# Maximum rows of an eight-core decoder layer moved by SBUF transfers instead of TensorE, with the score pass one tile further ahead

### What does this kernel compute?

```python
# x: (2, 512, 128); 16 query heads and 4 key heads of 64; all fp32
x = x + attn(layernorm(x), Wq, Wk, Wv, Wo)
#   attn: q, k rotated by rope; scores = q k^T / 8 + slope_h * (j - i); softmax over keys; @ v; @ Wo
x = x + xattn(layernorm(x), ctx (2, 32, 96), mask, W_q, W_k, W_v, W_o, b_o)   # 8 heads of 64
x = x + ffn(layernorm(x), ...)   # a second small attention, then a gated choice of 1 of 8 experts (128 -> 512 -> 128)
```

### Which lines change?

For heads 1 to 15 the four "m" matmuls and ScalarE's copy go; SP sends `mneg` into row 96 of `qaux` as 128 pieces of 16 bytes (the four maxima of one partition lie side by side). So query 4p + t now sits in partition p and column t, and "sq" reads its weights with a stride of four elements. Head 0 keeps the old way. `AHEAD` goes from 2 to 3. SP's issues follow PLAN, and the nine small constants are spread over heads 6 to 14. What SP issues behind the loop over PLAN, the loads of `w1`, `w2` and `w_msa`, keeps its place behind that loop, which now ends with head 15's row and the last constant.

```diff
-AHEAD = 2
+AHEAD = 3
 LATE = 2
-M_AT = 3
+ROWS_PE = 1
+LATER_AT = 6
...
                 plan.append(("sq", taken // QT, taken % QT))
+                if taken % QT == QT - 1:
+                    plan.append(("m", taken // QT))
                 taken += 1
-            if t == M_AT and v + 1 < H:
-                plan.append(("m", v + 1))
...
+            def maximum_row(n):
+
+                sp.wait_ge(a_mx, QT * n + QT)
+                sp.dma_start(qaux[MROW:MROW + 1, n % SLOTS].bitcast(F32).rearrange("o (q t) -> o q t", t=QT),
+                             mneg[:, n % 2].bitcast(F32)).then_inc(a_mdma[n % 2], 16)
...
-            score_operands(0)
...
-            for g in range(2, KV):
-                position_rows(g)
-                for p in range(2):
-                    score_operands(job_of(g, p))
+            later = [(lncols, ln_cols), (wproj, w_proj), (splitc, split_cols), (gatew, gate_w), (wmv, w_mv)]
+            later += [(dst, src.partition_broadcast(P)) for dst, src in ((box, bo_x), (gateb, gate_b), (eid, expert_id), (mask8, mask))]
+            for e in PLAN:
+                if e[0] == "hi" and JOBS[e[1]][0] == "q":
+                    high_operands(e[1])
+                elif e[0] == "lo" and JOBS[e[1]][0] == "q":
+                    low_operands(e[1])
+                    if e[1] == job_of(1, 0):
+                        sp.dma_start(wos[:], wo_att).then_inc(s_wo, 16)
+                elif e[0] == "m" and e[1] >= ROWS_PE:
+                    maximum_row(e[1])
+                elif e in (("st", G - 1, QT - 1), ("st", 2 * G - 1, QT - 1)):
+                    position_rows(e[1] // G + 2)
+                elif e[0] == "st" and e[2] == 1 and LATER_AT <= e[1] < LATER_AT + len(later):
+                    dst, src = later[e[1] - LATER_AT]
+                    sp.dma_start(dst[:], src).then_inc(s_later, 16)
             sp.wait_ge(a_whi, 2)
             sp.wait_ge(a_wlo, 2)
...
-                    nc.tensor.matmul(MAXB[t % 2][:], qaux[0:MROW, u, t * P:(t + 1) * P], khaux[0:MROW, g],
+                    nc.tensor.matmul(MAXB[t % 2][:], qaux[0:MROW, u].rearrange("k (q t) -> k t q", t=QT)[:, t], khaux[0:MROW, g],
...
-                elif kind == "m":
+                elif kind == "m" and e[1] < ROWS_PE:
...
-                        pe.wait_ge(a_mrow, n + 1)
+                        if n < ROWS_PE:
+                            pe.wait_ge(a_mrow, n + 1)
+                        else:
+                            pe.wait_ge(a_mdma[n % 2], 16 * len(range(n, ROWS_PE - 1, -2)))
...
-                elif kind == "m":
+                elif kind == "m" and e[1] < ROWS_PE:
```

More of the change, by code:

```diff
@@ L315, in decoder_kernel @@
         a_sq, a_mx, a_m, a_mrow = sem("a_sq"), sem("a_mx"), sem("a_m"), sem("a_mrow")
+        a_mdma = [sem(f"a_mdma{n}") for n in range(2)]
         a_st, a_exp, a_psum = sem("a_st"), sem("a_exp"), sem("a_psum")
@@ L392, in position_rows, with high_operands @@
                 sp.dma_start(qaux[AUX:AUX + 4, G * s:G * s + G].bitcast(F32), auxr[4 * g:4 * g + 4]).then_inc(a_qaux[s], 16)
-            def score_operands(i):
+            def maximum_row(n):
+                sp.wait_ge(a_mx, QT * n + QT)
+                sp.dma_start(qaux[MROW:MROW + 1, n % SLOTS].bitcast(F32).rearrange("o (q t) -> o q t", t=QT),
+                             mneg[:, n % 2].bitcast(F32)).then_inc(a_mdma[n % 2], 16)
+            def high_operands(i):
                 g, p = JOBS[i][1:]
@@ L404, in score_operands, with low_operands @@
                             sp.dma_start(dst[0:HD, u].bitcast(F32), qhi[half, i % 2].bitcast(F32)).then_inc(a_qh[i] if dst is qaux else a_q[i], 16)
+            def low_operands(i):
+                g, p = JOBS[i][1:]
                 sp.wait_ge(a_lo[i], 1)
@@ L564, in attention @@
                         mb, done = ROWB, a_den
-                        pe.wait_ge(a_mrow, H)
+                        pe.wait_ge(a_mrow, ROWS_PE)
                         if p == PAIRS - 1:
@@ L1175, in attention @@
                     nc.scalar.copy(vst[:, 2 * e[1]:2 * e[1] + 2].rearrange("p t g d -> p (t g d)"), MISC[b][:]).then_inc(a_mfree[b], 1)
-                elif kind == "m":
+                elif kind == "m" and e[1] < ROWS_PE:
                     n = e[1]
                     act.wait_ge(a_m, n + 1)
-                    nc.scalar.copy(qaux[MROW:MROW + 1, n % SLOTS], ROWB[0:1, :]).then_inc(a_mrow, 1)
+                    nc.scalar.copy(qaux[MROW:MROW + 1, n % SLOTS].rearrange("o (q t) -> o t q", t=QT),
+                                   ROWB[0:1, :].rearrange("o (t q) -> o t q", t=QT)).then_inc(a_mrow, 1)
                 elif kind == "st":
```

### What did one profiled run look like?

How to read it: one execution, slowest core, us unless ns; L and a number is a source line. 1 busy time by engine, 2 the same in 40 slices (tenths; PEclk the granted TensorE clock), 3 DMA queues, 4 the chain that set the end, 5 groups by cost and what they waited for, 6 DMA issues and landing times. The chain is left out here.

```text
span 209.5 us, 3514 instructions; the slowest of 8 cores (205.9 to 209.5 us)
## 1 busy us (share of the span) xinstructions
PE 193.5 (92%) x1293; PEld 125.7 (60%) x1293; DVE 149.6 (71%) x272; ACT 118.0 (56%) x208; POOL 103.1 (49%) x86
## 2 busy tenths in 40 slices
PE   7599989999999999999999999997899899987994
PEld 7467768745544546536464455575886444466993
DVE  3369946686989989979979978477967886026324
ACT  2258796897989676696466564441315376850020
POOL 7233566659476785774957654908030970001000
PEclk9958995999999999999999999999999999999999
DMA  5983265525404350510699900000000000000000
GB/s 93 249 222 73 57 150 116 136 61 120 21 0 105 75 125 6 119 31 7 147 239 305 325 38 0 0 3 0 0 3 0 3 0 0 3 0 3 0 2 13
DMA packets 8189, 14.94 MB, mean 71 GB/s; under 512 B 1931, under 2 KB 3083, under 8 KB 8012
## 3 DMA queue, kind: packets, MB, share of 16 engines
q1 hardware_dynamic: 8172, 14.72, 29.3%
HBM read 8.36 MB, written 0.07 MB: 40 GB/s over the span
## 5 line engine op out<-in xcount | busy, mean ns | idle before, releaser
L1185 ACT ACTIVATE probs<-bank 128x512 f32<-128x512 f32 x64 | 38.1, 599 | 21.8 <-PE bank L547 20.9
L906 DVE TENSOR_REDUCE mneg<-bank 128x1 fp32r<-128x512 f32 x64 | 42.2, 673 | 10.9 <-PE bank L518 10.7
L1300 POOL TENSOR_TENSOR psums<-psums,probs 128x512 f32<-128x512 f32 x32 | 43.4, 1358 | 11.5 <-ACT probs L1185 10.1
L546 PE MATMUL bank<-qaux,khaux 97*128 97x512 f32 x64 | 29.9, 467 | 2.0 <-ACT probs L1185 1.2
L554 PE MATMUL bank<-probs,vst 128*64 128x512 f32 x128 | 30.8, 604 | 0.0
L608 PE MATMUL bank<-onesb 128*128 128x128 bf16 x360 | 26.3, 233 | 1.2 <-DVE onesb L816 1.1
L1300 POOL TENSOR_TENSOR psums<-probs 128x512 f32<-128x512 f32 x16 | 20.4, 1276 | 13.2 <-ACT probs L1185 13.2
L518 PE MATMUL bank<-khaux,qaux 96*128 96x512 f32 x64 | 26.5, 422 | 0.4 <-DVE mneg L906 0.3
L547 PE MATMUL bank<-qfull,klohi 128*128 128x512 f32 x64 | 26.0, 406 | 0.0
L608 PEld LDWEIGHTS bank<-onesb 128*128 128x128 bf16 x360 | 23.6, 106 | 3.2 <-DVE onesb L816 1.1
L546 PEld LDWEIGHTS bank<-qaux,khaux 97*128 97x128 f32 x64 | 12.5, 195 | 20.4 <-issue 14.9
(11 more groups left out here) (194 smaller groups left out, 327.8 us busy)
## 6 DMA issues: line engine op xcount, KB each, us to landing
qfull<-qhi SPq DMA_DIRECT2D x16, 128.0 KB, 2.4
qfull<-qlo SPq DMA_DIRECT2D x16, 128.0 KB, 2.4
warena<-in_w SPq DMA_DIRECT2D x2, 1024.0 KB, 9.6
w2s<-in_w SPq DMA_DIRECT2D x1, 2048.0 KB, 17.2
qaux<-qhi SPq DMA_DIRECT2D x15, 128.0 KB, 2.3
cossin<-in_cos_sin SPq DMA_DIRECT2D x1, 512.0 KB, 7.3
warena<-in_rest_w SPq DMA_DIRECT2D x1, 512.0 KB, 9.1
prepw<-in_prep_w SPq DMA_DIRECT2D x1, 512.0 KB, 10.6
```

What stands on the lines that cost most here:

```text
L546: nc.tensor.matmul(STB[t % 2][:], khaux[0:MROW + 1, g, keys], qaux[0:MROW + 1, u], start=True, stop=False)
L906: nc.vector.tensor_reduce(mneg[:, n % 2, t:t + 1], MAXB[t % 2][:], AX.X, ALU.max, negate=True).then_inc(a_mx, 1)
L1185: nc.scalar.activation(probs[:, n % 4, t], STB[t % 2][:], ACT.Exp, scale=HD ** -0.5).then_inc(a_exp, 1)
L1300: ins = nc.gpsimd.tensor_tensor(sums, probs[:, n % 4, 0] if t == 1 else sums, probs[:, n % 4, t], ALU.add)
```

### How long did it take before?

| what | value |
| --- | --- |
| time, median of 3 (lowest, highest) | 210.59 us (210.2, 210.83) |
| the profiled execution: time; span of its slowest core | 211.35 us; 209.5 us |
| spans of the eight cores | 205.9 to 209.5 us |
| busy share of the span: TensorE, VectorE, ScalarE, GpSimd | 92%, 71%, 56%, 49% |
| SBUF transfer of a 64-partition operand (`qaux<-qhi`), issue to landing | 2.3 us |
| loads of late weights, issue to landing: `warena` (2 x 1 MB), `w2s` (2 MB), `w_msa` (0.5 MB) | 9.6, 17.2, 17.9 us |

### What was predicted before the run?

The prediction took TensorE to set the pace in the first attention, with VectorE close behind. From 210.6 us it took 4.5 us saved and added 0.3 us of waiting: 206.4 us, range 203.8 to 210.0 us.

### What happened to the run time?

Run time went up by 1.6%.

The changed kernel takes 214.49 us (213.44 to 214.72), against 210.71 us for the kernel before on the same chip: a ratio of the means of 1.0164, with an interval from 1.0113 to 1.0214. By that ratio it is slower by 3.5 us, where 206.4 us was forecast.

A forecast was written before the change was run, and what follows sets the result against it.

The forecast's parts named there:

- just fit: Behind the first attention: w_msa lands about 132 us, and GpSimd's 5.0 us idle ahead of rstd absorbs a 3 us delay.
- its way to the slower side: Loads issued some 5 us later or landing slower delay the second stage 4 to 5 us: 213 us; slower's chance 0.13.
- Head 15's reductions were put at 114 us: End of the first attention's last head: reductions, ended at 121 us before, may end at 114 us, then late weights go.
- 132 us was forecast: Late weights: w_msa lands 17.9 us after the reductions that may end at 114 us, at about 132 us.
- The gain: First attention: fifteen heads lose identity matmuls, at most 6.5 us off TensorE; two thirds counted on, 4.5 us.
- a flat third: First attention: new TensorE waits for VectorE's reductions leave two thirds of the at most 6.5 us, 4.5 us.
- 0.3 us was allowed for the first two heads: First two heads: SP's queue is busy with operands, so 0.3 us of waiting for the row's transfer was added.
- hidden as forecast: Row transfer: released about four slots or 7 us ahead of use; an operand transfer lands 2.3 us after issue.

### Why was the prediction wrong?

**The direction failed on one step: that the late weights "just fit".** The main cause of the slowdown is that the loads of w1, w2 and w_msa, 4.5 MB, are issued behind the last head's row, and the last of them, w_msa, lands too late for GpSimd, which waits for it before it works on the mask. With the change kept whole but these loads spread over heads 4 to 13, the kernel took 209.43 us (ratio to the kernel before 0.9921, interval 0.9886 to 0.9956), where the changed kernel has 1.0164; the difference, 0.0243 x 210.7, is 5.1 us. The other way round, the kernel before with nothing but these loads held back until the last maxima took 212.74 us (ratio 1.0091, 1.0053 to 1.0128). The mechanism was named in the prediction, as its way to the slower side, at 213 us; it was taken for the less likely case because three of its terms were too small:

- Head 15's reductions were put at 114 us; on the slowest core the last ended at 117.87 + 0.68 = 118.55 us. On the slowest core of the kernel before it had ended at 121.0 us, so it came 2.5 us earlier and not 7 us.
- Issue was taken as immediate. SyncE then issued the row, the mask, both halves of w1 and w2 first, and w_msa went out at 121.94 us, 3.4 us later.
- Landing took 18.3 us where 17.9 us was used. Together w_msa freed GpSimd at 140.3 us; 132 us was forecast.

GpSimd's first mask operation reads the mask alone, which by the page had landed 5.6 us after its issue at 119.10 us. It waited for w_msa because the kernel counts the nine constants and w_msa on one semaphore, `s_later`, and GpSimd waits there for all ten. A semaphore of its own for w_msa was not run.

From there the chain is short. rstd started 5.0 us after the last residual update began, where it had been 1.3 us: 3.7 us lost. TensorE stood idle for 4.16 us, and behind that the granted clock fell to the lower level, 1.2 GHz of 2.4: the score products of the second stage took 2.08 us for four where they had taken 1.13 us, with a mean clock of 0.84 from 138 to 160 us. The other 1.9 us of the 5.6 us (75.2 less 69.6) by which the part behind the first attention grew fall into this stretch: from the first reduction of the third attention to the end it is 46.6 to 46.7 us on every core of both kernels. On two cores where rstd came only 1.8 and 2.0 us later than before the granted clock did not fall behind the wait, and this part grew by 1.8 and 2.0 us. ScalarE's wait of 6.5 us for w2 cost nothing there: its next operation of the second stage, at 144.41 us, had TensorE to wait for (1.51 us idle). The Trainium skill, TensorE: Matmul & The Clock Gate, section "What's actually happening", says that the throttled clock is the default and that activity releases it; this trace agrees, with the idle 4.16 us ahead of the low stretch.

**The gain was mis-sized: 4.5 us was forecast, 0.5 us came** (113.3 to 112.8 us on cores that kept their clock). Three things are to be seen in the starts of every fourth score matmul on core 3, which give the us per head (head 15 up to its last one):

```
head      0    1-5    6-10   11-14   15     sum
before  6.86  33.82  33.37   24.17  5.21  103.43
after   7.63  32.62  34.05   23.30  5.24  102.84
```

First, a head's four identity matmuls cost 0.24 us and not 0.43 us. The 0.43 us was the busy time, in which pipelined instructions overlap; the timeline has 0.24 us from the first of them to the next matmul. So at most 15 x 0.24 = 3.6 us could come back. Where TensorE sets the pace it did come: 1.20 us over heads 1 to 5, 0.87 us over heads 11 to 14.

Second, heads 6 to 10, where rotary work for later heads and the finishing of earlier pairs (`onorm`) meet on VectorE, gave nothing and lost 0.68 us. That new waits for reductions would eat part of the saving was forecast, as a flat third; in these heads such waits, together with the strided loads below, took more than the whole 5 x 0.24 = 1.2 us. The timeline of core 3 before the change, VectorE first and then two weight loads of TensorE's score pass (PEld):

```profile
89.85 0.69 DVE L906 TENSOR_REDUCE mneg<-bank 128x1 fp32r<-128x512 f32 x1 [1.21 <-PE bank L518]
90.45 0.68 DVE L870 TENSOR_TENSOR rope_c<-bank,cossin 128x512 f32<-128x512 f32 x1
91.05 1.13 DVE L926 TENSOR_TENSOR onorm<-otsb,rden 128x512 f32<-128x512 f32 x1
...
95.01 1.28 DVE L906 TENSOR_REDUCE mneg<-bank 128x1 fp32r<-128x512 f32 x2
...
94.54 0.19 PEld L518 LDWEIGHTS bank<-khaux,qaux 96*128 96x128 f32 x1 [0.21 <-DVE mneg L906]
95.74 0.19 PEld L518 LDWEIGHTS bank<-khaux,qaux 96*128 96x128 f32 x1 [0.37 <-DVE mneg L906]
```

and the same stretch of core 3's timeline after it:

```profile
89.65 0.69 DVE L924 TENSOR_REDUCE mneg<-bank 128x1 fp32r<-128x512 f32 x1 [1.22 <-PE bank L533]
90.26 0.68 DVE L888 TENSOR_TENSOR rope_c<-bank,cossin 128x512 f32<-128x512 f32 x1
90.86 1.13 DVE L944 TENSOR_TENSOR onorm<-otsb,rden 128x512 f32<-128x512 f32 x1
...
94.79 1.27 DVE L924 TENSOR_REDUCE mneg<-bank 128x1 fp32r<-128x512 f32 x2
...
94.32 0.31 PEld L533 LDWEIGHTS bank<-khaux,qaux 96*128 96x128 f32 x1 [0.39 <-DVE mneg L924]
95.52 0.31 PEld L533 LDWEIGHTS bank<-khaux,qaux 96*128 96x128 f32 x1 [0.54 <-DVE mneg L924]
```

From the first reduction to the release of the last load it is 95.74 - 89.85 = 5.89 us before and 95.52 - 89.65 = 5.87 us after. VectorE works through this stretch without a gap, so its burst sets the length; this is read from the two traces, and no run changed the burst. The identity matmuls of two heads (at 89.65 and 94.88 us) stood behind the score matmul of 89.42 us that this burst starts from and ahead of the load that it releases; without them TensorE only waits longer: 0.39 and 0.54 us for 0.21 and 0.37 us. It is the burst and not VectorE's total: with its 24 reciprocals replaced by copies, some 6 to 9 us less work, the first attention stayed at 113.2 to 113.5 us in the kernel before and, with the late loads spread, at 112.9 to 113.1 us in the changed one, on cores that lost nothing to the clock, to head 0 or to a wait for operands.

Third, head 0 lost 0.77 us, where 0.3 us was allowed for the first two heads. TensorE waited 1.0 us there for an operand transfer of job 2 (heads 2 and 3), which a score pass one tile further ahead needs two slots earlier. The row's own transfer, on which the 0.3 us was put, was hidden as forecast: it lands 2.0 us after issue and no wait of TensorE in the changed kernel's trace names it.

**What the prediction did not price: the strided read.** A weight load of the score pass takes 308 ns with the stride of four elements and took 190 ns. The Trainium skill, SBUF — State Buffer, section "Door 1: The DMA port swizzle", tells of 16-byte lines and a penalty for each access that crosses to a new one; four fp32 elements are 16 bytes, and this trace agrees with 118 ns for 128 columns. Most of these loads are hidden behind the matmul ahead: with the strided read put into the kernel before, the TensorE-paced heads 11 to 14 grew by 0.13 us only, where 1.9 us would have been paid in full. Only a load that follows a wait is bare, as the two above. The rest of that run can't be charged to the stride, since ScalarE's row copy slowed down with it from 574 to 1088 ns and the kernel took 213.7 and 214.1 us. How much of the 0.68 us in heads 6 to 10 is the stride stays open.

**What the slowest core gained beside that: clock.** The kernel with spread loads is faster than the one before by 0.0079 x 210.7 = 1.7 us, more than the 0.5 us above. Part of it can be seen in the granted clock. In the profiled execution of the kernel before, it fell to the lower level between 28 and 38 us, in heads 0 and 1, on four of the eight cores, and their first attention took 114.4 to 116.2 us. The page before, of its slowest core, has this as the 5 of the seventh slice, 31 to 37 us:

```profile
PEclk9958995999999999999999999999999999999999
```

In this stretch it fell on no core of the changed kernel, and on three of the kernel with spread loads, which took 113.5 to 113.8 us. So of the 3.3 us by which the first attention of the slowest core got shorter (115.62 to 112.36 us), 2.3 us is clock and not the matmuls that went, by the 113.3 us of the cores that kept their clock before. Why the clock falls there less often after the change was not tested.

### What carries over to other kernels?

When issues of an in-order queue are tied to a plan, look at what stands behind the loop: here a new entry for the last head held back 4.5 MB that had gone out 18 us earlier (104.0 against 121.9 us), and the way to price it is issue, plus the issues ahead, plus landing, against the idle time of the first engine that waits for it. Spreading such loads needs the same care: a first spreading, with 1 MB of w1 issued 3.1 us ahead of an operand transfer, made TensorE wait 4.4 us for that transfer on one core and took 214.91 us. And take what an instruction costs a full engine from the distance of starts in the timeline and not from its busy time, stretch by stretch: a saving counts only where that engine, and not a burst of another, sets the pace.

### What was not expected of the hardware?

- Four matmuls of 128 columns with one-column weights show 0.43 us of busy time and take 0.24 us of TensorE's time.
- A weight load of 96 x 128 fp32 takes 190 ns packed and 308 ns at a stride of 16 bytes; behind a running matmul the difference nearly vanishes (0.13 us over 16 loads).
- ScalarE's copy of one row of 512 from PSUM to SBUF takes 574 ns in order and 1088 ns when it writes in the permuted order.
- A 128-piece transfer of 16 bytes each, from SBUF to one partition of SBUF, lands 2.0 us after issue, no slower than 2 KB pieces (2.3 us). An operand transfer of 128 KB issued 3.1 us after a 1 MB load was used only 7.7 us after its own issue.
